# A router's gate product with both halves of its weights side by side, and counting products in half precision

## The diff under test

The gate weights' hi and lo lie side by side, as 64 weight columns. Each chunk now takes two products, with hi and with lo of `hT`, so that the bank holds 64 rows: those of the weights' hi and those of their lo. (The product of lo with lo comes in, too.) ScalarE copies the 64 rows, and four true products with `pair`, two identity matrices on top of each other, turn them and add the halves; the sigmoid comes behind this. The selection is copied to half precision, and the triangle and the ones are in half precision, so the counting products are, too. That copy takes the place of a one-element instruction that only signalled.

```diff
-        tri = at("tri", [P, P], F, 205.25)
+        tri = at("tri", [P, P], HALF, 205.25)
+        ones16 = at("ones16", [P, P], HALF, 205.5)
...
-        gw = [at(f"gw_{s}", [P, C, E], R, 180.5 + 0.5 * n) for n, s in enumerate(("hi", "lo"))]
+        gw = at("gw", [P, C, 2, E], R, 180.5)
...
-        sgT = at("sgT", [E, BLK], F, 182)
+        lgT = at("lgT", [2 * E, BLK], F, 182)
+        pair = at("pair", [2 * E, E], F, 184.25)
...
+        sel16 = at("sel16", [P, NT, E], HALF, 205.75)
...
-            nc.scalar.activation(gw[0][:], gwf[:], ACT.Copy).then_inc(sem("gwhi"), 1)
+            nc.scalar.activation(gw[:, :, 0], gwf[:], ACT.Copy).then_inc(sem("gwhi"), 1)
...
+            nc.gpsimd.memset(ones16[:], 1.0).then_inc(sem("ones_in"), 1)
...
-            nc.vector.tensor_tensor(gw[1][:], gwf[:], gw[0][:], ALU.subtract).then_inc(sem("gwlo"), 1)
+            nc.vector.tensor_tensor(gw[:, :, 1], gwf[:], gw[:, :, 0], ALU.subtract).then_inc(sem("gwlo"), 1)
+            nc.vector.tensor_tensor(pair[:], ident[0:2 * E, 0:E], ident[0:2 * E, E:2 * E], ALU.add).then_inc(sem("gwlo"), 1)
...
-                nc.scalar.activation(sgT[:], bank[5][0:E], ACT.Sigmoid).then_inc(sem("sg_in"), 1)
+                nc.scalar.activation(lgT[:], bank[5][0:2 * E], ACT.Copy).then_inc(sem("sg_in"), 1)
...
                 nc.scalar.activation(scores[:, bass.ds(b * BT, BT)].rearrange("p j e -> p (j e)"), bank[6][:, 0:BT * E],
-                                     ACT.Copy).then_inc(sem("sc_in"), 1)
+                                     ACT.Sigmoid).then_inc(sem("sc_in"), 1)
...
-            for k, (l, r) in enumerate(((0, 0), (0, 1), (1, 0))):
-                m = nc.tensor.matmul(bank[5][0:E], gw[l][:, c], hT[c][:, r], start=c == 0 and k == 0,
-                                     stop=c == C - 1 and k == 2)
+            for k in range(2):
+                m = nc.tensor.matmul(bank[5][0:2 * E], gw[:, c].rearrange("p s e -> p (s e)"), hT[c][:, k],
+                                     start=c == 0 and k == 0, stop=c == C - 1 and k == 1)
...
-                m = nc.tensor.transpose(bank[6][:, j * E:(j + 1) * E], sgT[:, j * P:(j + 1) * P], ident[0:E, 0:E])
+                m = nc.tensor.matmul(bank[6][:, j * E:(j + 1) * E], lgT[:, j * P:(j + 1) * P], pair[:], start=True, stop=True)
...
-            pe.wait_ge(sem("gwlo"), 1)
+            pe.wait_ge(sem("gwlo"), 2)
...
+            pe.wait_ge(sem("ones_in"), 1)
             pe.wait_ge(sem("sel_in"), 1)
-            sel = big[3][:].rearrange("p n e -> p (n e)")
+            sel = sel16[:].rearrange("p n e -> p (n e)")
             nc.tensor.matmul(bank[6][:], tri[:], sel, start=True, stop=True)
-            nc.tensor.matmul(bank[7][:], onesq[:], sel, start=True, stop=True).then_inc(sem("cnt_in"), 1)
+            nc.tensor.matmul(bank[7][:], ones16[:], sel, start=True, stop=True).then_inc(sem("cnt_in"), 1)
...
-            v.tensor_scalar(small[:, 4, 0:1], small[:, 3, 0:1], 1.0, None, ALU.mult).then_inc(sem("sel_in"), 1)
+            v.tensor_copy(sel16[:], sel).then_inc(sem("sel_in"), 1)
```

## The computation

```python
def _L0_ffn_ref(x, gate_w, e_bias, Wu, Wd, Wsu, Wsd):     # T = 2048 tokens, H = 512, E = 32 experts, K = 4
    h = x.reshape(-1, H)
    logits = h @ gate_w                                   # [2048, 32]
    scores = jax.nn.sigmoid(logits)
    sfc = scores + e_bias[None, :]
    ...                                                   # 2 of 4 groups, then topk_idx: 4 of 32 experts
    topk_w = jnp.take_along_axis(scores, topk_idx, axis=1)
    topk_w = topk_w / (jnp.sum(topk_w, axis=-1, keepdims=True) + 1e-20) * SCALE
    combine = jnp.zeros((T, E), scores.dtype).at[jnp.arange(T)[:, None], topk_idx].add(topk_w)
    up = jnp.einsum('th,ehi->tei', h, Wu)
    routed = jnp.einsum('tei,te,eih->th', _relu2(up), combine, Wd)
    shared = _relu2(h @ Wsu) @ Wsd
    return (routed + shared).reshape(orig_shape)
x = x + _L0_attn_ref(_layernorm(x, axis=-1), ...)         # mixing of tokens, then a dense layer of 2048 channels
x = x + _L0_ffn_ref(_layernorm(x, axis=-1), ...)
```

## The kernel as it stood

| what | before |
|---|---|
| median of 3 runs | 1072.97 us (1072.26 to 1073.72) |
| span of the profiled execution | 1070.5 us |
| PE (TensorE products) busy | 1054.2 us, 98% |
| PEld (weight loads) busy | 845.2 us, 79% |
| DVE (VectorE) busy | 590.4 us, 55% |
| ACT (ScalarE) busy | 538.5 us, 50% |
| POOL (GpSimd) busy | 438.8 us, 41% |
| chain that ended last | PE 93%, DVE 5%, issue, POOL and ACT 1% each |
| granted TensorE clock | 9 tenths or more in all 40 slices |

### One profiled run, no edit

One profiled execution on the slowest core, in us unless ns is written; L12 is line 12 of the kernel. 1 busy time (PEld: TensorE's weight loads), 2 busy tenths in 40 slices (PEclk: granted clock), 3 DMA queues, 4 the chain that ended last, 5 costly groups with the idle time before them and its releaser, 6 DMA issues.

```text
span 1070.5 us, 17312 instructions
## 1 busy us (share of the span) xinstructions
PE 1054.2 (98%) x4896; PEld 845.2 (79%) x4897; DVE 590.4 (55%) x1113; ACT 538.5 (50%) x893; POOL 438.8 (41%) x327
## 2 busy tenths in 40 slices
PE   6999999999999999999999999999999999999998
PEld 2556888888788878887887888888888888888886
DVE  7987947904680467040016796945555555555515
ACT  5553546332333233333345434367777776767742
POOL 1031303221122122211223433478787877887742
PEclk9999999999999999999999999999999999999999
DMA  8605296516421742334256691168987899787667
GB/s 278 235 1 197 89 336 208 173 60 251 151 90 59 255 153 85 111 123 157 86 210 208 244 305 40 37 186 175 265 192 203 224 225 291 170 164 161 89 206 281
DMA packets 97604, 186.66 MB, mean 174 GB/s; under 512 B 15496, under 2 KB 34952, under 8 KB 97168
## 3 DMA queue, kind: packets, MB, share of 16 engines
q1 hardware_dynamic: 78304, 150.58, 40.6%
q0 software_dynamic: 18816, 34.64, 16.9%
q10 hardware_dynamic: 432, 0.79, 0.3%
HBM read 137.78 MB, written 58.98 MB: 184 GB/s over the span
## 4 chain that ended last, share of the span: by engine, by line
PE 93%; DVE 5%; issue 1%; POOL 1%; ACT 1%; DMA 0%; SPq 0%; DVEq 0%; ACTq 0%; POOLq 0%
PE bank L631 41%; PE bank L953 23%; PE bank L1567 14%; PE bank L535 5%; PE bank L1559 3%; PE bank L1575 2%; PE bank L964 1%; PE bank L974 1%; PE bank L1023 1%; DVE bns L248 0%; POOL mix_lo L372 0%; DVE hb L800 0%; DMA f<-in_L_attn_x 0%; PE bank L589 0%; PE bank L572 0%
## 5 line engine op out<-in xcount | busy, mean ns | idle before, releaser
L934 POOL TENSOR_TENSOR ksp_lo<-ra,ksp_hi 128x512 fp32r<-128x512 f32 x96 | 144.3, 1503 | 443.9 <-ACT ksp_hi L884 443.8
L1567 PE MATMUL bank<-w,xT 128*128 x672 | 158.8, 379 | 1.7 <-ACT xT L1633 0.9
L953 PE MATMUL bank<-vring,ksp_hi 128*128 128x512 f32 x512 | 159.4, 393 | 0.0
L1715 DVE TENSOR_TENSOR wd_lo<-w,wd_hi 128x1024 fp32r<-128x1024 f32 x84 | 103.0, 1226 | 79.0 <-ACT wd_hi L1650 65.4
L876 ACT ACTIVATE ra<-bank 128x512 f32<-128x512 f32 x96 | 57.4, 598 | 175.6 <-PE bank L631 171.3
L1567 PEld LDWEIGHTS bank<-w,xT 128*128 128x128 f32 x672 | 126.9, 189 | 22.1 <-issue 2.5
L631 PE MATMUL bank<-wd_hi,aT 128*128 128x512 f32 x336 | 125.8, 415 | 0.2 <-issue 0.2
L884 ACT ACTIVATE ksp_hi<-ra 128x512 fp32r<-128x512 f32 x96 | 60.7, 632 | 121.2 <-PE bank L953 120.7
L953 PEld LDWEIGHTS bank<-vring,ksp_hi 128*128 128x128 f32 x512 | 95.6, 188 | 20.0
L631 PE MATMUL bank<-xcT_hi,wck_lo 128*128 128x512 f32 x256 | 101.7, 397 | 0.0
L631 PE MATMUL bank<-xcT_lo,wck_hi 128*128 128x512 f32 x256 | 101.5, 396 | 0.0
(11 more groups left out here) (274 smaller groups left out, 2031.2 us busy)
## 6 DMA issues: line engine op xcount, KB each, us to landing
vring<-wcv_d SPq DMA_DIRECT2D x64, 512.0 KB, 3.3
w<-in_L_ffn_Wu SPq DMA_DIRECT2D x32, 512.0 KB
w<-in_L_ffn_Wd SPq DMA_DIRECT2D x32, 512.0 KB
hT_d<-hT SPq DMA_DIRECT2D x16, 512.0 KB, 3.9
hTb<-hT_d SPq DMA_DIRECT2D x3, 2048.0 KB
raw_wcv<-in_L_attn_Wcv SPq DMA_DIRECT2D x4, 1024.0 KB, 7.0
raw_wck<-in_L_attn_Wck SPq DMA_DIRECT2D x4, 1024.0 KB, 9.6
f<-in_L_attn_x SPq DMA_DIRECT2D x4, 1024.0 KB, 7.0
```

Source lines behind the costliest of these rows:

```text
L934: nc.gpsimd.tensor_tensor(ksp[1][:, i % 2], ra[:, i % 2], ksp[0][:, i % 2], ALU.subtract).then_inc(sem("klo_in"), 1)
L953: m = nc.tensor.matmul(bank[to + j][:], ksp[l][:, i % 2, j * P:(j + 1) * P], rhs(r), start=i == 0 and k == 0, stop=i == last and k == 2)
L1567: m = nc.tensor.matmul(bank[4 + u][:, 0:EI], xT4[:, u, c * P:(c + 1) * P], slot_of(wu8[:, :, c * EI:(c + 1) * EI], e), start=c == 0, stop= ...
L1715: nc.vector.tensor_tensor(lo, slot_of(wd8, e), hi, ALU.subtract).then_inc(sem("wl4"), 1)
```

## Measured

Change in run time: -0.26%.

| | before | after |
|---|---|---|
| median of 20 runs each | 1071.96 us (1070.44 to 1074.53) | 1069.32 us (1067.52 to 1071.75) |
| ratio to before | | 0.9974, 95% interval 0.9967 to 0.9981 |
| span of the profiled execution | 1070.5 us | 1066.1 us |
| PE busy | 1054.2 us, 98% | 1050.9 us, 99% |
| DVE / ACT busy | 590.4 / 538.5 us | 592.4 / 543.1 us |

The kernel became faster by 0.26%, about 2.8 us; the two medians are 2.6 us apart. A ratio in this document is estimated from the single runs and is not the quotient of the two medians, so the two can say something different by a microsecond or so.

The account below looks back on a forecast made before the run. TensorE was taken to bound the kernel where the change acts (busy 98% of the span). Gate products -3.7, counting -1.25 and turning +1.8 sum to -3.1 us, from 1073.0 to 1069.9 us, range 1068.6 to 1071.6.

Parts of the forecast that it names:

- That TensorE bounds both places: Gate products and counting: products follow without a gap, so TensorE time added or removed should move the end by as much.
- 16 x 0.23 us off for the gate products: Gate product: its third pass goes, one of three 128x512 products per chunk, 16 in all, 3.7 us less.
- 1.72 us of counting becomes 0.46 us: Two counting products: two passes each become one in half precision, estimated 0.23 us per 512 columns, a gain of 1.25 us.
- 1.4 to 2.2 us more for the turning products: Turning a block's scores: eight passes replace four single-pass transposes, 0.35 to 0.55 us more per block, four times.
- That VectorE's copy of the selection to half precision delays nothing: Ahead of the counting: the copy adds some 0.3 us, while TensorE has other products for 0.8 us or more.
- The strongest way to the other side: Turning products: each pass waits for its weight load, 0.22 us per pass, 5.6 us more in all, kernel takes 1073.6 us.
- The sum: Whole kernel: -3.7 - 1.25 + 1.8 = -3.1 us, which gives 1069.9 us, from 1073.0.
- The three terms: On TensorE: gate products -3.7 us, counting products -1.25 us, turning products +1.8 us.

Follow-up runs that it names:

- the gate's part: Changed kernel with the counting products back in full precision on the float32 selection; 1071.13 us beside 1071.65 us, ratio 0.9987 (0.9973 to 1.0002).
- the counting part: Kernel before with only the counting products in half precision (selection copied, triangle and ones in half); 1070.76 us beside 1071.65 us, ratio 0.9988 (0.9974 to 1.0001).

## Looking back

### Why the prediction was right, and which term was mis-sized

The change made the kernel faster by 0.26% (ratio 0.9974, interval 0.9967 to 0.9981; 1069.32 us in place of 1071.96 us). The cause is TensorE's own work in places where the chain that ended last is TensorE's: 16 of 48 gate products gone (-3.6 us) and the two counting products in half precision (-1.27 us), against dearer products that turn the logits to tokens x 32 (+2.56 us). Run alone, the gate's part (fewer products, dearer turn) took 0.9987 of the time and the counting part 0.9988, together 0.9975. Each of the two intervals reaches just above 1, so for each alone it is the trace that shows the gain: between the end of stage 1 and the start of stage 4 it was 1.12 us for the gate's part, 1.71 us for the counting (of which some 0.45 us are a wait that went away) and 2.50 us with both.

- **That TensorE bounds both places, so that a product less is time less: right, with a small loss.** With the third gate product left out and nothing else changed the kernel took 1069.20 us in place of 1071.65 us (ratio 0.9968, interval 0.9955 to 0.9981). In its trace 3.0 us were gone by the start of stage 4, of 3.6 us that the products had cost. Half a microsecond went where TensorE waits for others: at the handover from stage 2 to 3 it waited 1.5 us for a load, where it had waited 1.1 us for VectorE. That handover is 21 us in which the chain runs through VectorE. It begins when TensorE's work of stage 2 ends, so a product less before it still counts.
- **16 x 0.23 us off for the gate products: right.** A block's twelve gate products took 2.76 us and its eight take 1.86 us, 0.90 us less, 3.6 us in all; 3.7 us were forecast. A product with 64 weight columns took the same 0.23 us as one with 32.
- **1.72 us of counting becomes 0.46 us: right**, 0.45 us measured. The forecast took the rate of other half-precision products in the trace, 0.043 us for 96 columns. The Trainium skill (FP8 and Floating Point Precision, section TensorE Precision Notes) says that true FP32 makes four passes through the array. The profile shows two records of such a product, but its 0.86 us for 512 columns against 0.227 us for a float32r product is a factor of 3.8, which agrees with four.
- **1.4 to 2.2 us more for the turning products: this term was mis-sized; it was 2.56 us.** Four transposes took 0.36 us, four true products take 1.00 us, 0.64 us more per block. The forecast took 0.92 us from eight records 0.115 us apart, of products with 128 moving columns, and then counted a little off for having only 32. There was nothing to take off, and something to add. With every turning product done five times over, the added records cost 0.112 us each at the full clock, hardly less than with 128 moving columns; the series of eight costs 0.10 us beyond that, which distances between records do not show. With 32 rows in place of 64 the turn took the same 1.00 us. With operands in float32r, so that each product is one record, it took 0.55 us, which is four records and the same 0.10 us. The Trainium skill (TensorE: Matmul & The Clock Gate, section LDWEIGHTS) says that a weight load costs by its columns, not its rows, columns / 1.2 in ns; for the 128 columns here that is an estimated 107 ns. The equal 1.00 us for 32 and 64 rows agrees with the first part. The figure does not hold for all loads of 128 columns here: the four float32 transposes cost 0.09 us each and the half-precision products 0.043 us each. So it is not shown that a record of the turn costs what its weight load takes; what is shown is that neither its rows nor its moving columns set the price. The weight loads of those two, kernel before (durations ns min/median/max), are of 128 columns both:

```profile
L1008 PEld LDWEIGHTS bank<-ident,sgT x16: 133/136/138, 286.3 to 594.2; 32*128 32x128 f32 x16
```

```profile
L1165 PEld LDWEIGHTS bank<-hot_q,hot_p x64: 96/98/100, 662.3 to 681.4; 128*128 128x128 f16 x64
```

- **That VectorE's copy of the selection to half precision delays nothing: right.** It took 0.43 us and ended 1.7 us before the counting began. On ScalarE, Copy and Sigmoid in each other's place took 0.57 and 0.28 us, where Sigmoid and Copy had taken 0.59 and 0.26 us.
- **The strongest way to the other side, turning products of 0.22 us per pass, did not come**: 0.125 us.
- **The sum: near the mark in part by luck.** The three terms as measured come to -2.3 us, not the -3.1 us of the forecast. The measured ratio says -2.8 us, its interval -2.0 to -3.5 us. In the traces, up to the start of stage 4, it is -2.50 us. Two things beside the terms went into that. A wait of TensorE for GpSimd in stage 3 is gone, which with the slower products around it brought some 0.45 us. At the handover from stage 2 to 3 some 0.4 us were lost: the first three blocks should have brought 0.8 us by then and brought 0.4 us, as an operation of VectorE took 0.96 us in place of 0.67 us. So one term was 0.8 us too small, and what of this came back in the measured time was not forecast. The forecast's time, 1069.9 us, beside 1069.32 us measured, also starts from three runs of the kernel before with a median of 1073.0 us, 1.0 us above the median of all twenty; from 1071.96 us the same sum gives 1068.9 us. That operation of VectorE, before and after:

```profile
569.16 0.67 DVE nsc L253
```

```profile
568.19 0.96 DVE nsc L256
```

- **What stays open.** The profiled spans differ by 4.4 us, 1.7 us of that in stage 4, whose code did not change; its length ranges over 2.6 us in the seven traces without added turns. TensorE's waits in stage 4 are 0.8 us in the shortest and 2.3 us in the longest of them, so waits are over half of it; what makes them come and go was not isolated. Nor was it found why making the four transposes per block true products cost 4.3 us by the medians (ratio 1.0044) when the trace accounts for 3.0 us.

### What to carry to other kernels

Where TensorE's work is the chain that ends last, laying the hi and lo halves of the weights side by side saves one of the three products that two split values take. With 32 columns per half the wider block cost nothing: 0.23 us a product, as before. Count the way back with it: true products in full precision that replace transposes left two records each, at 0.112 us a record and 0.10 us a series, with 32 as with 64 rows; here the way back took 2.56 of the 3.6 us. Counts of a 0/1 selection went in half precision from 0.86 us to 0.23 us for each 512 columns. Before a difference of two single profiles is explained, see how much the untouched stages differ, and how much of that is waits.

### What the runs showed that was not expected

- With the turning products done five times over, forty records of 32-column products in a row brought the granted clock from 1.00 to 0.50, and the twelve products behind them took 4.36 us in place of 2.97 us. The eight-record series of the changed kernel left it at 1.00. Multiplying an operation to measure its price can thus bring a cost that the single one does not have.
- A float32r true product of 32 moving columns on 128 weight columns (64 rows) costs more than a float32 transpose with as many columns (32 rows): 0.55 us against 0.36 us for four.
- Up to 2.6 us of stage 4 come and go between kernels whose stage 4 is the same. Of the two kernels' chains that ended last TensorE has 93% and 92%, and 91% with the transposes made true products, but 89% in the gate part alone and 78% to 82% in the other four variations. There the chain runs through GpSimd's indirect transfers for a part of stage 4, so TensorE's work alone does not set the length of that stage.
